# The last gated update of a four-layer network, moved from a stage of its own into the batches of the state-space stage

## Chip, core and metric

The kernel runs on one core of one Trainium2 chip. The core has five engines with queues of their own: TensorE (PE in the profile; PEld is its weight load), VectorE (DVE), ScalarE (ACT), GpSimd (POOL) and SyncE (SP), which here only issues transfers. The metric is the device time of one execution in microseconds, and the median over runs.

## What is computed

The network has four layers over x, 8 batches of 512 tokens with 128 channels. Each layer adds a branch, gated by another:

```python
    xn = _layernorm(x, axis=-1)
    s = _L3_attn_ref(xn, ...)             # a state-space layer, 4 heads
    g = _silu(_L3_ffn_ref(xn, ...))       # its gate; ends in gelu(l2norm(z @ Wff))
    x = x + s * g
    return x
```

The state-space branch ends with

```python
        y = (y_intra + y_inter).reshape(b, L, NHEADS, HEADDIM)
        y = y + D[None, None, :, None] * x
        y = y * jax.nn.silu(z)
        return y.reshape(b, L, D_INNER) @ W_out
```

## The kernel before

All activations lie transposed in SBUF, channels on the 128 partitions and the 4096 tokens along the free axis, in four tiles of 128x4096 f32 that live from start to end: X (the residual), XN (its norm), SX (the branch s) and GX (the gate before its Silu). The program is a row of stages. A stage is a block in which each engine runs its own instruction list, written out by hand in Python; the lists meet only through semaphores. At a stage's end all engines meet in a barrier, then GpSimd clears the stage's semaphores, one range for each call of `sems`, each followed by another barrier (lines 35 and 36).

The last two stages matter here. `ssm_phase` takes the state-space layer batch by batch, one turn for each of 8 batches. In a turn, TensorE projects XN into PSUM banks, VectorE makes the angles and their remainder (L3360 to L3378), ScalarE makes the gates of z (`gate`, L3241), roots, sine and cosine; VectorE normalises the keys and queries (L3388, L3390) and takes 1 from the cosine (L3394); then for each of 4 heads TensorE spreads the sine and cosine (L3170), VectorE rotates (L3406, L3408, `prepare`) and takes a minimum for the decay (L3418), ScalarE adds biases (L3266) and makes the decays (L3291, L3293), GpSimd adds the rotated halves (L3313) and weighs the diagonal blocks (L3337), TensorE multiplies keys and queries (L3181), VectorE weighs them (L3429, L3432) and TensorE sums up (L3193). GpSimd's `steps` (L3323, L3329) make twelve products and sums on 128x512 at the start of a turn. At the end of a turn VectorE multiplies with the gate of z (L3451), and TensorE projects with W_out into bank 7 (`out`, L3147) in the turn after. ScalarE's `finish` (L3237) copies bank 7 to SX. Its semaphore `s` tells TensorE that bank 7 may be used for the angles of a later batch. SP loads two rows of the decay into SBUF for each batch, dtb and ellb (L3100, L3105), and the ellb loads of a batch wait for the decays of the batch before.

`update_phase` then runs over all 4096 tokens in 4 parts of 1024: ScalarE makes the Silu of GX in place (L3655), VectorE the product with SX (L3662) and the sum with X (L3664), SP stores X to the output (L3671).

Of the kernel before, what the change touches and what calls it, by code (L numbers as in the profile page):

```python
# [12 lines left out]
ALU = mybir.AluOpType  # L13
ACT = mybir.ActivationFunctionType
AX = mybir.AxisListType

B, T, C = 8, 512, 128
NT = B * T
# [3048 lines left out]
            sp.wait_ge(P["stored"], 32)  # L3067


def ssm_phase(nc, K):  # L3070


    XN, SX, cst, W, Rd, COL = K["XN"], K["SX"], K["cst"], K["w3a"], K["Rd"], K["COL"]
    H = 4
    TWO_PI_HI, TWO_PI_LO = 6.28125, float(2 * np.pi - 6.28125)
    MAGIC = 1.5 * 2.0 ** 23
    Q_, K_ = 0, 1
    with ExitStack() as ctx:
        S = sems(nc, ctx, "ss", "dx bcps ang pj2 xt sq ms std rs norm at th n n1 c1 c2 clamp "
                 "sin abs cos cosm turn yz sps s z0 z0sb z1 z1sb")  # L3080
        R = sems(nc, ctx, "ssr", "dt", 2)
        HD = sems(nc, ctx, "sh", "ell cps b0 t2 turned qk low dec m1 m2 dm a y", H)
        ps = ctx.enter_context(nc.psum_tensor("ss_ps", [128, 8, T], F32))
# [9 lines left out]

        @block.sync
        def _(sp):
            for i in range(B):
                if i >= 2:
                    sp.wait_ge(S["at"], i - 1)
                for h in range(H):
                    sp.dma_start(dtb[32 * h:32 * h + 32, i % 2, :], Rd[0, i * H + h:i * H + h + 1, :].to_broadcast([32, T])  # L3100
                                 ).then_inc(R["dt"][i % 2], 16)
                for h in range(H):
                    sp.wait_ge(HD["dec"][h], i)
                    sp.wait_ge(HD["low"][h], i)
                    sp.dma_start(ellb[:, h, :], Rd[1, i * H + h:i * H + h + 1, :].to_broadcast([128, T])  # L3105
                                 ).then_inc(HD["ell"][h], 16)

        @block.tensor
        def _(pe):
# [122 lines left out]

        @block.scalar
        def _(act):
            def finish(i):
                act.wait_ge(S["sps"], i + 1)
                act.activation(SX[:, i * T:(i + 1) * T], ps[:, 7, :], ACT.Copy).then_inc(S["s"], 1)  # L3237

            def gate(i, n):
                act.wait_ge(S[f"z{n}"], i + 1)  # L3240
                act.activation(zs[:, i % 2, n, :], ps[:, 7, :], ACT.Silu).then_inc(S[f"z{n}sb"], 1)  # L3241

            def gates_and_roots(i):
                gate(i, 0)
                act.wait_ge(S["bcps"], i + 1)
                act.wait_ge(S["norm"], i)
                act.activation(sq[:], ps[:, 3:5, :], ACT.Square).then_inc(S["sq"], 1)
                gate(i, 1)
                act.wait_ge(S["ms"], i + 1)
                act.activation(sq[:], ps[:, 0:2, :], ACT.Ln, bias=cst("eps")).then_inc(S["std"], 1)  # L3250
                act.wait_ge(S["std"], i + 1)
                act.activation(sq[:], sq[:], ACT.Exp, scale=-0.5).then_inc(S["rs"], 1)
                act.wait_ge(S["clamp"], i + 1)
                now = th[:]
                act.activation(now[:, 2, :], now[:, 0, :], ACT.Sin).then_inc(S["sin"], 1)
                act.activation(now[:, 1, :], now[:, 0, :], ACT.Abs).then_inc(S["abs"], 1)
                act.wait_ge(S["abs"], i + 1)
                act.activation(now[:, 1, :], now[:, 1, :], ACT.Sin, scale=-1.0, bias=cst("halfpi")).then_inc(S["cos"], 1)

            def turn(i):  # L3260
                def biased(h):

                    if h:
                        act.wait_ge(HD["t2"][h - 1], i + 1)
                    for n in range(2):
                        last = act.activation(tb[:, n, :], bc[:, n, :], ACT.Identity,  # L3266
                                              bias=W("bc_b")[:, n * H + h:n * H + h + 1])
                    last.then_inc(HD["b0"][h], 1)

                act.wait_ge(S["norm"], i + 1)  # L3270
                biased(0)
                act.wait_ge(S["pj2"], i + 1)
                act.wait_ge(HD["y"][H - 1], i)
                act.activation(xt[:].rearrange("p j f -> p (j f)"), ps[:, 5:7, :].rearrange("p n t -> p (n t)"),
                               ACT.Copy).then_inc(S["xt"], 1)
                if i:
                    finish(i - 1)

                act.activation(table[:, i:i + 1], cst("eps"), ACT.Exp)
                for h in range(H):  # L3280
                    if h + 1 < H:
                        biased(h + 1)

                    act.wait_ge(HD["ell"][h], 16 * (i + 1))
                    act.wait_ge(HD["low"][h], i + 1)
                    act.wait_ge(HD["y"][h], i)
                    for jk in range(NB):
                        at, n = KEYS_AT[jk], T - 128 * jk
                        g, o = at // T, at % T
                        fall = COL[:, 3, jk, i * H + h:i * H + h + 1]  # L3290
                        last = act.activation(dec[:, h, at:at + 128], low[:, h % 2, jk, :], ACT.Exp, bias=fall)  # L3291
                        if n > 128:
                            act.activation(dec[:, h, at + 128:at + n], ellb[:, h, (jk + 1) * 128:T], ACT.Exp,  # L3293
                                           bias=fall)
                    last.then_inc(HD["dec"][h], 1)
                if i + 1 < B:
                    gates_and_roots(i + 1)

            gates_and_roots(0)
            for i in range(B):  # L3300
                turn(i)
            finish(B - 1)

        @block.gpsimd
        def _(g):
# [46 lines left out]
        def _(v):  # L3352
# [11 lines left out]
            def one_turn(i):  # L3364
# [13 lines left out]
                v.tensor_scalar(now[:, 0, :], now[:, 0, :], 3.1415925, -3.1415925, ALU.min,  # L3378
                                ALU.max).then_inc(S["clamp"], 1)

            add_angles(0)
            one_turn(0)
            for i in range(B):
# [8 lines left out]
                last.then_inc(S["norm"], 1)  # L3392
                v.wait_ge(S["cos"], i + 1)
                v.tensor_scalar(th[:, 1, :], th[:, 1, :], 1.0, None, ALU.subtract).then_inc(S["cosm"], 1)  # L3394
                v.wait_ge(S["norm"], i + 1)

                def prepare(h):
# [51 lines left out]
                v.wait_ge(S["sps"], i)  # L3449
                v.wait_ge(S["z1sb"], i + 1)  # L3450
                v.tensor_tensor(y[:], ps[:, 5:7, :], zs[:, i % 2], ALU.mult).then_inc(S["yz"], 1)  # L3451


def rows_at(places, n):
# [184 lines left out]
    return get  # L3639


def update_phase(nc, K, layer, out):

    X, SX, GX = K["X"], K["SX"], K["GX"]
    PARTS = 4
    N = NT // PARTS
    with ExitStack() as ctx:
        S = sems(nc, ctx, f"u{layer}", "gate prod added stored", 1)
        block = ctx.enter_context(nc.Block())

        @block.scalar
        def _(act):
            for n in range(PARTS):
                p = slice(n * N, (n + 1) * N)
                act.activation(GX[:, p], GX[:, p], ACT.Silu).then_inc(S["gate"], 1)  # L3655

        @block.vector
        def _(v):
            for n in range(PARTS):
                p = slice(n * N, (n + 1) * N)  # L3660
                v.wait_ge(S["gate"], n + 1)
                v.tensor_tensor(SX[:, p], SX[:, p], GX[:, p], ALU.mult).then_inc(S["prod"], 1)  # L3662
                v.wait_ge(S["prod"], n + 1)
                v.tensor_tensor(X[:, p], X[:, p], SX[:, p], ALU.add).then_inc(S["added"], 1)  # L3664

        @block.sync
        def _(sp):
            for n in range(PARTS):
                p = slice(n * N, (n + 1) * N)
                sp.wait_ge(S["added"], n + 1)  # L3670
                sp.dma_start(out[:, p], X[:, p]).then_inc(S["stored"], 16)  # L3671
            sp.wait_ge(S["stored"], 16 * PARTS)


def zero_phase(nc, zero):
    with nc.Block() as block:
        @block.vector
# [4 lines left out]
def network(nc, A, out, places):  # L3682

    with ExitStack() as ctx:
        K = {"A": A}
# [67 lines left out]
        with ExitStack() as layer:  # L3753
            last = weights(layer, "w3a")
            scratch("Rd", [2, B * 4, T], F32)
            tile(layer, "COL", [128, 4, NB, B * 4], F32)
            branch = layer.enter_context(ExitStack())
            third = [weights(branch, "w3"), last]
            stacks = branch.enter_context(ExitStack())
            tile(stacks, "VA", [128, NT // 128, 16, 9], F32, "3")  # L3760
            tile(stacks, "qs", [128, 2, GH, T], BF16)
            tile(stacks, "ks", [128, 2, GH, T], BF16)
            norm_and_split_phase(nc, K, "s3", K["w3"], gated=True, qscale=float(1 / np.sqrt(C)), stacks=(K["qs"], K["ks"]),
                                 loads=third)
            column_attention_phase(nc, K)
            stacks.close()
            l2_gelu_and_rows_phase(nc, K, [weights(branch, "w3r")])
            branch.close()
            ssm_phase(nc, K)
        update_phase(nc, K, "3", out)  # L3770


# [27 lines left out]
```

## Time and profile before

| | us |
|---|---|
| median of 3 runs | 3205.24 |
| lowest and highest run | 3196.32, 3207.53 |
| profiled execution | 3220.01 |
| its span, first to last instruction | 3218.3 |
| busy in the span: PE, DVE, ACT, POOL | 2404.4, 2274.9, 1679.2, 947.1 |

The profile is of one execution. Times in it count from the start of its span. "L3394" is line 3394 of the kernel before. Idle time of an engine is shown with the engine whose work ended it. The state-space stage begins at about 2859 us and the update stage at 3202.8, so the change touches only the last tenth of the span.

### The profile page before, as it was taken

The numbers are of one execution on the slowest core, as the hardware profiler recorded it, in microseconds if no ns is written. First come the engines' busy times: TensorE is split into PE (matmuls) and PEld (weight loads), VectorE is DVE, ScalarE is ACT, GpSimd is POOL, SyncE is SP. The second block draws the span as 40 slices with busy tenths as digits, with TensorE's granted clock in tenths as the row PEclk, the third lists the DMA queues.
The fourth block names the chain that finished last, engine by engine and source line by source line (L and its number), as shares of the span: only waits on it lengthen the run. The fifth ranks groups of instructions, "written<-read, shape, count | busy, mean of one in ns | idle before, by whom it ended". The sixth has DMA issues, their size and how long they took to land. (4 is left out here: it accounts for less than half of the span.)

```text
span 3218.3 us, 38510 instructions
## 1 busy us (share of the span) xinstructions
PE 2404.4 (75%) x10040; PEld 1016.8 (32%) x10040; DVE 2274.9 (71%) x5999; ACT 1679.2 (52%) x3012; POOL 947.1 (29%) x986
## 2 busy tenths in 40 slices
PE   7655355443686999777999978877878888868886
PEld 2111144342242433333333323222332111224443
DVE  6999399999575665454655555557848999757776
ACT  3444134231463666552212117664658999777775
POOL 0222465653044554311000014320002000028885
PEclk8777555555797999988999988888998999989998
DMA  3111664521465555323001104320003112101110
GB/s 119 52 52 52 152 115 89 93 34 17 123 210 118 117 121 112 79 103 81 28 30 30 30 15 85 76 46 0 1 15 110 45 43 45 28 28 33 33 33 34
DMA packets 346550, 211.34 MB, mean 66 GB/s; under 512 B 160456, under 2 KB 330360, under 8 KB 345848
## 3 DMA queue, kind: packets, MB, share of 16 engines
q1 hardware_dynamic: 309760, 191.98, 22.7%
q0 software_dynamic: 19712, 14.96, 3.6%
q10 hardware_dynamic: 16896, 2.36, 0.5%
q8 instruction: 67, 1.10, 0.1%
q14 instruction: 115, 0.94, 0.1%
HBM read 136.18 MB, written 62.52 MB: 62 GB/s over the span
## 5 line engine op out<-in xcount | busy, mean ns | idle before, releaser
L2875 ACT ACTIVATE ca_pw<-ca_ps,ca_mx 128x512 f32<-128x512 f32 x512 | 342.8, 931 | 9.9 <-DVE ca_mx L2911 9.9
L2749 DVE CUSTOM_DVE_ANT_0 mx_sums<-mx_ps,w_w2f 128x512 f32<-128x512 f32 (+3 forms) x512 | 220.4, 486 | 155.2 <-PE mx_ps L2727 155.2
L2911 DVE TENSOR_REDUCE ca_mx<-ca_ps 128x1 f32<-128x512 f32 x512 | 311.1, 673 | 1.4 <-PE ca_ps L2841 1.4
L2706 PE MATMUL gm_ps<-gm_h,w_w2f 128*128 128x512 f32 x512 | 245.4, 612 | 0.0
L2875 ACT ACTIVATION_READ_ACCUMULATOR ca_pw<-ca_ps,ca_mx 128x1 f32 x512 | 230.6, 450 | 0.0
L2841 PE MATMUL ca_ps<-qs,ks 128*128 128x512 bf16 x512 | 177.0, 399 | 49.4 <-ACT ca_pw L2875 31.5
L2457 ACT ACTIVATE ta_pw<-ta_ps,w_cst 128x1280 f32<-128x1280 f32 x128 | 168.0, 1322 | 47.5 <-PE ta_ps L2339 41.0
L2180 ACT ACTIVATE at_pw<-at_ps 128x1280 f32<-128x1280 f32 x128 | 154.8, 1236 | 71.1 <-PE at_ps L2145 70.8
L2781 ACT ACTIVATE gm_h<-gm_ps,w_w2f 128x512 f32<-128x512 f32 x64 | 44.0, 688 | 253.1 <-PE gm_ps L2706 253.1
L2595 DVE TENSOR_TENSOR ta_pw<-ta_pw,w_cst 128x384 f32<-128x384 f32 x128 | 70.6, 551 | 131.7 <-ACT ta_pw L2457 103.8
L2503 POOL DMA_INDIRECT Acc<-XN,f_idx x64 | 105.7, 1651 | 162.1 <-DVE XN L2566 147.5
L563 PE MATMUL ex_hps<-ex_xgt,ex_w 128*128 128x128 f32 x384 | 90.7, 410 | 73.6 <-ACT ex_xgt L676 62.2
L2194 POOL MEMSET at_qs<- 128x2048 bf16 x4 | 7.0, 1805 | 457.0 <-POOLq L36 457.0
L2852 PE MATMUL ca_o<-ca_pw,ca_vs 128*32 128x512 f32 x1024 | 138.3, 616 | 2.1 <-POOL ca_vs L2886 2.1
L2210 DVE TENSOR_TENSOR at_pw<-at_pw,w_cb_f 128x384 f32<-128x384 f32 x128 | 69.6, 548 | 82.3 <-ACT at_pw L2180 82.3
L555 PE MATMUL ex_tps<-w_cst,ex_xg 128*128 128x128 f32 x48 | 19.7, 411 | 140.9 <-DMA ex_xg<-Xt,ex_idx 140.9
L2841 PEld LDWEIGHTS ca_ps<-qs,ks 128*128 128x128 bf16 x512 | 40.1, 97 | 252.6 <-ACT ca_pw L2875 215.6
L2706 PEld LDWEIGHTS gm_ps<-gm_h,w_w2f 128*128 128x128 f32 x512 | 89.3, 189 | 91.7 <-issue 91.7
L2886 POOL TENSOR_TENSOR ca_vs<-VA,ca_rz 128x64 f32<-128x64 f32 x64 | 19.1, 298 | 331.9 <-DVE ca_rz L2898 331.9
L2159 PE MATMUL at_o<-at_pw,at_va 128*32 128x512 f32 (+3 forms) x1024 | 96.5, 475 | 25.3 <-issue 24.3
L2202 POOL TENSOR_SCALAR_AFFINE_SELECT at_pw<-at_pw 128x128 f32<-128x128 f32 x128 | 72.5, 566 | 134.5 <-ACT at_pw L2180 134.5
L595 DVE TENSOR_TENSOR rs_yp<-rs_bank,rs_lay 128x64 f32<-128x64 f32 x512 | 109.1, 214 | 2.3
(573 smaller groups left out, 6386.3 us busy)
## 6 DMA issues: line engine op xcount, KB each, us to landing
Pd<-s_p SPq DMA_DIRECT2D x64, 384.0 KB
ex_w<-e_w SPq DMA_DIRECT2D x48, 256.0 KB
ta_qs<-Pd SPq DMA_DIRECT2D x192, 64.0 KB
ta_ks<-Pd SPq DMA_DIRECT2D x192, 64.0 KB
Qd<-rp_q SPq DMA_DIRECT2D x4, 2048.0 KB, 10.0
ss_ellb<-Rd SPq DMA_DIRECT2D x32, 256.0 KB, 3.3
mx_qs<-Pd SPq DMA_DIRECT2D x192, 32.0 KB
mx_ks<-Pd SPq DMA_DIRECT2D x192, 32.0 KB
```

Source lines behind the costliest of these rows:

```text
L563: last = pe.matmul(hps[:, e % EG, s, :], w1[:, e, s, :], xgt[:, e, :], start=True, stop=True)
L595: return v.tensor_tensor(yp[:, m % 2, half], st[:, m % 2], lay[:, a, m, RR + half, :].unsqueeze(1).to_broadcast([128, N, N]), ALU.mult)
L2159: last = pe.matmul(O[32 * a:32 * a + 32, G % 2, jk * 128:T], va[:, jk, G % GROUPS * GH + a].rearrange("p d x -> p (d x)"), pw[:, (GH * G + ...
L2180: act.activation(pw[:, s % BUF, 0:SPAN], ps[:, s % 2, 0:SPAN], ACT.Exp, scale=float(1 / np.sqrt(D))).then_inc(S["power"], 1)
L2457: act.activation(pw[:, s % BUF, 0:SPAN], ps[:, s % 2, 0:SPAN], ACT.Square, scale=0.25 * 0.5 ** 0.5, bias=cst("rhalf")).then_inc(S["power"], 1)
L2503: g.indirect_dma_start(Acc, bass.IndirectOffsetOnAxis(ap=idx[:, u // 2, at:at + 1], axis=0), y[:, u % 2, c, :], None, compute_op=ALU.add). ...
L2706: last = pe.matmul(mps[:, f, :], W(("h1", "h2")[n - 2])[:, j * 512 + f * 128:j * 512 + (f + 1) * 128], src[:, j, :], start=(j == 0), stop= ...
L2749: last = v.tensor_tensor_reduce(out=sums[:, u, at:at + n], in0=ps[:, u, at:at + n], in1=K["w2f"]("down")[:, T - n:T], scale=-1.0, scalar=3 ...
L2841: pe.matmul(ps[:, q % BANKS, :], ks[:, G % 2, h % GH, jk * 128:(jk + 1) * 128], qs[:, G % 2, h % GH, :], start=True, stop=True).then_inc(S ...
L2852: last = pe.matmul(O[32 * a:32 * a + M, G % 2, :], vs[:, h % BUF, jk, :], pw[:, h % BUF, jk, :], start=False, stop=(a == GH - 1 and jk == ...
L2875: act.activation(pw[:, h % BUF, jk, :], ps[:, (h * NB + jk) % BANKS, :], ACT.Exp, bias=mx[:, h % H, jk:jk + 1], accum_out=z[:, h % H, jk:j ...
L2911: v.tensor_reduce(mx[:, h % H, jk:jk + 1], ps[:, q % BANKS, :], AX.X, ALU.max, negate=True).then_inc(S["top"], 1)
```

## The change

`update_phase` and its call are taken out. `ssm_phase` gets the output as an argument and does the update for each batch itself:

- ScalarE: `block_gate(i)` makes the Silu of batch i's part of GX, just ahead of the two gates of z of the same batch; `finish`, the copy of bank 7, is taken out.
- VectorE: a new `finish(i)` multiplies bank 7 with GX into SX and then adds SX to X. It stands in the turn after its batch's, behind the subtraction from the cosine and ahead of head 0; for the last batch it stands at the end of the list. The semaphore `s` is now counted by its product.
- SP: `store(i)` stores 128x512 of X. In the turn's list it stands behind the ellb loads, two batches late; the last two stand at the end.

```diff
-def ssm_phase(nc, K):
+def ssm_phase(nc, K, out_to):
         @block.sync
         def _(sp):
+            def store(i):
+                sp.wait_ge(S["sum"], i + 1)
+                sp.dma_start(out_to[:, i * T:(i + 1) * T], X[:, i * T:(i + 1) * T]).then_inc(S["stored"], 16)
+
             for i in range(B):
...
+                if i >= 2:
+                    store(i - 2)
+            store(B - 2)
+            store(B - 1)
+            sp.wait_ge(S["stored"], 16 * B)
...
         @block.scalar
         def _(act):
-            def finish(i):
-                act.wait_ge(S["sps"], i + 1)
-                act.activation(SX[:, i * T:(i + 1) * T], ps[:, 7, :], ACT.Copy).then_inc(S["s"], 1)
+            def block_gate(i):
+                act.activation(GX[:, i * T:(i + 1) * T], GX[:, i * T:(i + 1) * T], ACT.Silu).then_inc(S["gx"], 1)
...
             def gates_and_roots(i):
+                block_gate(i)
                 gate(i, 0)
...
-                if i:
-                    finish(i - 1)
...
-            finish(B - 1)
...
+            def finish(i):
+                here = slice(i * T, (i + 1) * T)
+                v.wait_ge(S["sps"], i + 1)
+                v.wait_ge(S["gx"], i + 1)
+                v.tensor_tensor(SX[:, here], ps[:, 7, :], GX[:, here], ALU.mult).then_inc(S["s"], 1)
+                v.wait_ge(S["s"], i + 1)
+                v.tensor_tensor(X[:, here], X[:, here], SX[:, here], ALU.add).then_inc(S["sum"], 1)
...
                 v.tensor_scalar(th[:, 1, :], th[:, 1, :], 1.0, None, ALU.subtract).then_inc(S["cosm"], 1)
+                if i:
+                    finish(i - 1)
                 v.wait_ge(S["norm"], i + 1)
...
+            finish(B - 1)
...
-            ssm_phase(nc, K)
-        update_phase(nc, K, "3", out)
+            ssm_phase(nc, K, out)
```

VectorE's list at the start of the last turn reads, before (ss_bc and ss_rot are the normalised keys and queries, ss_th the angles, ss_t head 0's rotation, ss_low its minimum):

```order
L3390 SCALAR_TENSOR_TENSOR ss_rot<-ss_ps,w_w3a,ss_sq 128x512
L3394 TENSOR_SCALAR ss_th<-ss_th 128x512
L3406 SCALAR_TENSOR_TENSOR ss_t<-ss_ps,ss_tb 128x512
L3408 SCALAR_TENSOR_TENSOR ss_t<-ss_rot,w_w3a,ss_ps 128x512
L3406 SCALAR_TENSOR_TENSOR ss_t<-ss_ps,ss_tb 128x512
```

and after the change, with the lines of the changed kernel, where L3408 is the subtraction and L3422 the first instruction of head 0:

```order
L3404 SCALAR_TENSOR_TENSOR ss_rot<-ss_ps,w_w3a,ss_sq 128x512
L3408 TENSOR_SCALAR ss_th<-ss_th 128x512
L3391 TENSOR_TENSOR SX<-ss_ps,GX 128x512
L3393 TENSOR_TENSOR X<-X,SX 128x512
L3422 SCALAR_TENSOR_TENSOR ss_t<-ss_ps,ss_tb 128x512
L3424 SCALAR_TENSOR_TENSOR ss_t<-ss_rot,w_w3a,ss_ps 128x512
```

Two instructions came in between the subtraction and head 0. SP's list at its end reads, before and then after:

```order
L3100 DMA ss_dtb<-Rd 32x512 x4
L3105 DMA ss_ellb<-Rd 128x512 x4
L3078 UNCONDITIONAL_BRANCH
L3666 UNCONDITIONAL_BRANCH
L3671 DMA out<-X 128x1024 x4
```

```order
L3098 DMA out<-X 128x512
L3104 DMA ss_dtb<-Rd 32x512 x4
L3109 DMA ss_ellb<-Rd 128x512 x4
L3098 DMA out<-X 128x512 x3
L3078 UNCONDITIONAL_BRANCH
```

The four stores of 1024 tokens became eight of 512; five of them are issued between loads, and of the three in the last row only the last needs the last batch.

## Rows read from the trace of the kernel before

**Rows 1.** Busy us of each engine by stretch, with PE clock, DMA share, GB/s
```profile
3062.60:3103.10 40.50, 35.12 (x116) 16.43 (x116) 30.06 (x62) 29.08 (x52) 32.46 (x37) 1.00 0.11 33
...
3202.80:3218.30 15.50, 0.00 (x0) 0.00 (x0) 9.53 (x8) 5.18 (x5) 0.00 (x0) 0.52 0.33 135
```

**Rows 2.** Timeline of the end: start, us, engine, line, [idle before <-releaser]
```profile
3200.22 0.60 ACT L3237 ACTIVATE SX<-ss_ps 128x512 f32<-128x512 f32 x1 [13.31 <-PE ss_ps L3147]
3202.82 1.28 ACT L3655 ACT_TABLE_LOAD   x1 [2.01 <-PEq L36]
...
3205.21 1.23 DVE L3662 TENSOR_TENSOR SX<-SX,GX 128x1024 f32<-128x1024 f32 x1 [8.73 <-ACT GX L3655]
...
3213.65 1.23 DVE L3664 TENSOR_TENSOR X<-X,SX 128x1024 f32<-128x1024 f32 x1
```

**Rows 3.** Stores, GB/s of the update stage, SP's last wait, barrier after the state-space stage
```profile
L3671 SPq DMA_DIRECT2D out<-X x4: 332/335/338, 3207.7 to 3214.9; - x4
DMA to landing us min/median/max: 2.6/2.6/2.6
...
GB/s 0 0 0 0 0 0 0 0 0 0 0 0 0 0 85 402 412 412 42 0 0 412 412 412 116 0 0 338 412 412 190 0 0 275 402 423 254 0 0 0
...
L3647 SPq COMPARE_BRANCH  x1: 33/33/33, 3217.5 to 3217.5; - x1
...
L36 PEldq EVENT_SEMAPHORE  x3: 51/51/51, 3201.8 to 3202.8; - x3
```

**Rows 4.** Single lines: duration ns min/median/max, first and last start us
```profile
L3360 DVE TENSOR_TENSOR ss_th<-ss_ps,ss_dtb x8: 690/692/693, 2862.8 to 3147.0; 128x512 f32<-128x512 f32 x8
...
L3418 DVE TENSOR_TENSOR ss_low<-ss_ellb,COL x32: 680/690/714, 2883.7 to 3183.6; 128x512 f32<-128x512 f32 x32
...
L3394 DVE TENSOR_SCALAR ss_th<-ss_th x8: 904/915/1214, 2876.9 to 3162.3; 128x512 f32<-128x512 f32 x8
...
L3370 DVE TENSOR_SCALAR ss_th<-ss_th x8: 427/427/428, 2865.3 to 3151.7; 128x512 f32<-128x512 f32 x8
...
L3313 POOL TENSOR_TENSOR ss_kq<-ss_t x64: 1261/1274/1662, 2883.9 to 3185.9; 128x512 f32<-128x512 f32 x64
```

**Rows 5.** Timeline of the last turn, around the place of the change
```profile
3151.70 0.60 ACT L3241 ACTIVATE ss_zs<-ss_ps 128x512 f32<-128x512 f32 x1 [4.02 <-PE ss_ps L3111]
...
3161.09 1.88 PE L3147 MATMUL ss_ps<-ss_y,w_w3a 128*128 128x512 f32 x4
...
3162.28 0.92 DVE L3394 TENSOR_SCALAR ss_th<-ss_th 128x512 f32<-128x512 f32 x1
...
3162.99 1.33 POOL L3329 TENSOR_TENSOR ss_mm<-ss_mm,ss_own 128x512 f32<-128x512 f32 x1
...
3164.28 1.04 POOL L3323 TENSOR_TENSOR ss_mm<-w_cst,COL 128x512 f32<-128x512 f32 x1
...
3165.35 0.69 DVE L3406 SCALAR_TENSOR_TENSOR ss_t<-ss_ps,ss_tb 128x512 f32<-128x512 f32 x1 [2.16 <-PE ss_ps L3170]
...
3167.87 0.68 DVE L3418 TENSOR_TENSOR ss_low<-ss_ellb,COL 128x512 f32<-128x512 f32 x1
3167.99 1.33 ACT L3266 ACTIVATE ss_tb<-ss_bc,w_w3a 128x512 f32<-128x512 f32 x2 [1.35 <-DVE ss_t L3408]
...
3168.03 2.88 POOL L3313 TENSOR_TENSOR ss_kq<-ss_t 128x512 f32<-128x512 f32 x2 [0.35 <-DVE ss_t L3408]
...
3170.96 2.42 PE L3181 MATMUL ss_ps<-ss_kq 128*128 128x512 f32 x8 [0.97 <-POOL ss_kq L3313]
...
3171.83 2.15 POOL L3337 TENSOR_TENSOR ss_dec<-ss_dec,ss_mm 128x128 f32<-128x128 f32 x4 [0.92 <-ACT ss_dec L3291]
...
3174.08 0.29 DVE L3429 TENSOR_TENSOR ss_dec<-ss_ps,ss_dec 128x128 f32<-128x128 f32 x1 [0.83 <-POOL ss_dec L3337]
```

**Rows 6.** SP's queue: the dt loads and the next ellb loads
```profile
3106.25 1.81 SPq L3100 DMA_DIRECT2D ss_dtb<-Rd  x4
3131.17 15.56 SPq L3105 DMA_DIRECT2D ss_ellb<-Rd  x4
```

More of the change, by code:

```diff
@@ L3067, in _ @@
             sp.wait_ge(P["stored"], 32)
-def ssm_phase(nc, K):
+def ssm_phase(nc, K, out_to):
     XN, SX, cst, W, Rd, COL = K["XN"], K["SX"], K["cst"], K["w3a"], K["Rd"], K["COL"]
+    X, GX = K["X"], K["GX"]
     H = 4
@@ L3079, in ssm_phase @@
         S = sems(nc, ctx, "ss", "dx bcps ang pj2 xt sq ms std rs norm at th n n1 c1 c2 clamp "
-                 "sin abs cos cosm turn yz sps s z0 z0sb z1 z1sb")
+                 "sin abs cos cosm turn yz sps s gx sum stored z0 z0sb z1 z1sb")
         R = sems(nc, ctx, "ssr", "dt", 2)
@@ L3639, in view @@
     return get
[L3642 to L3672, printed above, removed]
 def zero_phase(nc, zero):
```

## The prediction, on record before the changed kernel ran

> **What bounds the kernel now.** I read the page first, then the busy time by stretch, then the timeline of the end, then one turn of the state-space stage instruction by instruction. One turn is one batch of 512 tokens, and there are eight.
>
> The busy times show two kinds of stretch at the end of the program. In a turn of the state-space stage no engine is full: of 40.5 us TensorE works 35.1, GpSimd 32.5, VectorE 30.1, ScalarE 29.1 [rows 1]. The turn is held by hand-overs between them, so an instruction added to VectorE costs nothing while it lies inside a wait, and its full length where it does not. The last stretch, from 3202.80 to 3218.30, is the update stage alone: TensorE and GpSimd do nothing, VectorE is busy 9.5 us of 15.5 [rows 1]. It begins when everything else has ended, so every microsecond of it is on the path: a load of the Silu table, the first Silu, then four pairs of product and sum, each pair releasing one store [rows 2].
>
> **What is removed.** The update stage goes: the table load at 3202.82, the wait of VectorE for the first 128x1024 Silu until 3205.21, eight VectorE instructions back to back until 3213.65 + 1.23 = 3214.88 [rows 2], and the last store, issued at 3214.9 and landed 2.6 us later. SP goes on at 3217.5, and the span closes 0.8 us later, at 3218.3 [rows 3]. ScalarE's copy of the last bank, 0.60 us from 3200.22, goes too [rows 2].
>
> **What stands at the end instead.** TensorE's last projection, which released that copy at 3200.22, now releases VectorE's product. The sum, in steps:
> - product of a PSUM bank with the gate, 128x512: 0.69, as the product of a bank with dt of the same size [rows 4]; to 3200.91
> - sum of two SBUF operands, 128x512: 0.69, as the minimum of two SBUF operands [rows 4]; to 3201.60. The hand-over between them I count as nothing: the eight old instructions of 1.23 us took 9.67 us from the first start to the last end [rows 2]
> - store issued 0.02 later (3214.88 to 3214.9 before) at 3201.62; it landed 2.6 after its issue with 512 KB. This one has 256 KB. The old stores moved their bytes at 412 GB/s [rows 3], so 256 KB less is 0.6 us less. Bounds 2.0 and 2.6; I take the middle, 2.3: 3203.92
> - the end of the stage. The update stage had one group of semaphores to clear, the state-space stage has three, each followed by a barrier. Its last work ended at 3200.82 [rows 2] and the last event of its third barrier came at 3202.8 [rows 3]: 2.0 us, against the update stage's 0.8. Those 2.0 now close the span, at 3205.9.
>
> That is 3218.3 - 3205.9 = 12.4 us off the span; with the store at its bounds 12.1 to 12.7.
>
> **What is added inside the turns.** Seven times, per turn:
> - ScalarE, one Silu of 128x512 ahead of the first gate. The gate, the same function on the same shape, takes 0.60, and ScalarE sits idle 4.02 us in front of it, between the load of the table and TensorE's projection [rows 5]. Cost 0; without that cover, 0.6 a turn.
> - ScalarE loses its copy of the bank (0.60, as at the end). The next piece that others wait for is the bias at 3167.99, and before it ScalarE idled 1.35 us for VectorE [rows 5]. So the relief turns into a longer wait: 0.
> - VectorE, product and sum (1.38 us) between the subtraction at 3162.28 and the first instruction of head 0 at 3165.35. VectorE idles 2.16 us there, for TensorE's spread. The bank it needs is ready at 3161.09 + 1.88 = 3162.97, before the subtraction ends at 3163.20 [rows 5]. So the pair would run to 3164.58 and leave 0.77. Queued behind it are the rotation of head 0 and its minimum, for which GpSimd, ScalarE and TensorE all wait.
> - SP, one store a turn behind the four loads of ellb, and two at the end. Its sum is most of a turn old, so SP does not wait. Behind it come the dt loads of a later batch and then the next ellb load, which stood 23.1 us behind the dt loads (3106.25 + 1.81 to 3131.17) [rows 6]. One issue is 0.34 us [rows 3]. Cost 0; with no such gap it would be 0.34.
>
> **Where the sum meets GpSimd.** GpSimd works through its own products all this time, and two rows show that the two engines hold each other up. The subtraction takes 0.915 us by the median and up to 1.214, where another of its form, at a moment when GpSimd rests, takes 0.427 [rows 4]. And GpSimd's first sum for head 0, which begins at 3168.03 behind VectorE's minimum of two SBUF operands at 3167.87 [rows 5], is in the group whose usual 1.274 goes up to 1.662 [rows 4]: 0.39 more. The new sum has two SBUF operands as well. It is ready at 3163.89, inside a GpSimd sum that runs to 3162.99 + 1.33 = 3164.32 [rows 5]. I let it wait to there and end at 3165.01, still 0.34 before VectorE is wanted. GpSimd's next product, begun at 3164.28, is late by 0.39 (the row just named) to 0.69 (the whole sum). GpSimd had 0.35 us idle at the end of its products [rows 5], so at worst they end at 3167.68 + 0.69 = 3168.37; VectorE's minimum then holds it for a whole 0.69, and two sums of 1.27 end at 3171.60. GpSimd's next piece began at 3171.83, for ScalarE. TensorE's products of head 0, which began at 3170.96 and took 2.42, would end at 3174.07 in place of 3173.38, and VectorE took them at 3174.08, waiting for GpSimd [rows 5]. Even the worst of it just fits. I take 0, with bounds of 0 and 0.5 us a turn, since nothing is left over at the end of that sum.
>
> The Trainium skill (SBUF — State Buffer, section "SBUF: two separate sides") says that VectorE and GpSimd share one pair of ports under an exclusive lock, which a VectorE instruction with two SBUF inputs also takes against a GpSimd instruction that reads SBUF, and that whoever starts first keeps it to its end. The two rows agree. By the rule as by the rows the sum waits for the GpSimd instruction in flight, and the 12.4 us stand; the rule would cost time only if GpSimd's following instruction got the lock first, which is the slower rival below.
>
> **The sum.** The profiled execution took 3220.01 us with its span of 3218.3; it becomes 3207.6. It lay 14.8 us above the median of 3205.24, so I carry the difference over: 3205.24 - 12.4 = 3192.8, or 0.39% less. The three runs spread over 11.2 us. About 0.5%, 16 us, is what a measurement of this kernel can tell from no change, and my forecast lies inside it.
>
> **Rivals.**
> - *The turns get a little longer.* GpSimd's slack is used up, and each of seven turns grows by 0.5 us: 3.5, so 3196.3. For it: the sum above leaves 0.01 us at its worst. Against: it piles the upper bounds.
> - *The sum waits behind all of GpSimd's products (slower).* If GpSimd's instructions, issued back to back, keep the ports until its queue runs dry at 3167.68, VectorE's sum ends at 3168.37 and head 0 begins there in place of 3165.35: 3.0 us a turn, seven times 21.1, less 12.4: 3213.9, above before. It decides from 1.8 us a turn on. Against it: in eight turns the subtraction never took more than 1.214, less than one GpSimd instruction of waiting [rows 4].
> - *ScalarE's relief counts.* Had the copy's 0.60 us been on the turn's path, seven of them give 4.2 more: 3188.6. Against: the 1.35 us idle behind it.
> - *The stores don't leave the end.* If those of the turns queued up, the last would land late, up to the 7.5 us that four old issues took [rows 2, 3] after 3201.6: 5 us of the gain gone, 3198. Against: a store every turn on DMA engines that are 0.11 busy [rows 1].
>
> **Chances.** Forecast 0.63; turns a little longer 0.13; slower rival 0.07; ScalarE's relief 0.07; stores 0.02; something I don't see 0.08. The forecast's own range, from the bounds of the sum and the spread of medians, is 3186 to 3199. Cut to 8 in 10 with the others, the range is 3183 to 3204: it takes in the slightly longer turns and the relief, and leaves out the slower rival. The spread of medians puts about a quarter of the forecast beyond 16 us (0.16), relief adds 0.05, the unseen 0.04: faster 0.25. Slower by over 16 us needs 4.1 us a turn; with the unseen 0.05. The rest, 0.70, is within 0.5%.
>
> **What would show it.** In the profile after: the span ends near 3206; VectorE's eight products take 0.69 each; the sums take about 1.1 in the turns, 0.4 of it waiting, and 0.69 at the end; VectorE's idle time before head 0 falls from 2.16 to about 0.35; the subtractions stay as far apart as now (2876.9 to 3162.3 for eight, 40.8 us a turn) [rows 4]; ScalarE's 4.02 us idle falls to 3.4; the last store lands 2.0 to 2.6 us after its issue, and 2.0 us follow. The prediction is wrong if the turns change by more than 0.2 us, if a sum takes over 2 us, or if the end behind the last landing is much over 2.0.

## The result and the profile after

| | before, us | after, us |
|---|---|---|
| median | 3203.93 (12 runs) | 3194.77 (12 runs) |
| lowest and highest | 3196.32, 3211.95 | 3187.86, 3197.55 |
| profiled execution | 3220.01 | 3194.88 |
| its span | 3218.3 | 3193.2 |

The ratio is 0.9970, with a 95% interval of 0.9959 to 0.9980: 9.6 us less, between 6.4 and 13. The changed kernel is faster by a little: the interval leaves out no change, and the gain is less than the 0.5% named ahead. The two profiled spans differ by 25 us, far more than the medians. The profiles have to say what of that is the change.

The end of the program comes first: VectorE, TensorE and SP in the profile after, timeline, against [rows 2].

```profile
3184.29 1.23 DVE L3467 TENSOR_TENSOR ss_y<-ss_ps,ss_zs 128x1024 f32<-128x1024 f32 x1 [2.56 <-PE ss_ps L3202]
3185.57 1.98 PE L3156 MATMUL ss_ps<-ss_y,w_w3a 128*128 128x512 f32 x4 [1.32 <-DVE ss_y L3467]
3187.59 0.69 DVE L3391 TENSOR_TENSOR SX<-ss_ps,GX 128x512 f32<-128x512 f32 x1 [2.08 <-PE ss_ps L3156]
3188.31 0.69 DVE L3393 TENSOR_TENSOR X<-X,SX 128x512 f32<-128x512 f32 x1
...
3189.03 0.33 SPq L3098 DMA_DIRECT2D out<-X  x1
```

The product stands where ScalarE's copy stood, product and sum take 0.69 each, and the store is issued at once. SP's own row then shows when it went on, against [rows 3]:

```profile
L3078 SPq COMPARE_BRANCH  x1: 33/33/33, 3191.1 to 3191.1; - x1
```

So the store landed 2.1 us after its issue, and 2.1 us later the span ended, at 3193.2. From the last projection's end to the span's end it takes 5.6 us, where the prediction had 5.7 (3200.22 to 3205.9) and before took 18.1 (3200.22 to 3218.3).

Next the turn, in the same profile, against [rows 5]: VectorE, GpSimd, ScalarE and TensorE around the place of the change.

```profile
3141.73 0.60 ACT L3249 ACTIVATE ss_zs<-ss_ps 128x512 f32<-128x512 f32 x1 [3.38 <-PE ss_ps L3120]
...
3152.31 0.91 DVE L3408 TENSOR_SCALAR ss_th<-ss_th 128x512 f32<-128x512 f32 x1
...
3153.01 1.33 POOL L3335 TENSOR_TENSOR ss_mm<-ss_mm,ss_own 128x512 f32<-128x512 f32 x1
3153.14 0.68 DVE L3391 TENSOR_TENSOR SX<-ss_ps,GX 128x512 f32<-128x512 f32 x1
...
3153.85 1.05 DVE L3393 TENSOR_TENSOR X<-X,SX 128x512 f32<-128x512 f32 x1
...
3154.31 1.50 POOL L3329 TENSOR_TENSOR ss_mm<-w_cst,COL 128x512 f32<-128x512 f32 x1
...
3155.37 0.69 DVE L3422 SCALAR_TENSOR_TENSOR ss_t<-ss_ps,ss_tb 128x512 f32<-128x512 f32 x1 [0.47 <-PE ss_ps L3179]
...
3158.01 1.33 ACT L3275 ACTIVATE ss_tb<-ss_bc,w_w3a 128x512 f32<-128x512 f32 x2 [1.83 <-DVE ss_t L3424]
...
3158.12 2.95 POOL L3319 TENSOR_TENSOR ss_kq<-ss_t 128x512 f32<-128x512 f32 x2
...
3161.12 2.42 PE L3190 MATMUL ss_ps<-ss_kq 128*128 128x512 f32 x8 [1.10 <-POOL ss_kq L3319]
...
3161.85 2.15 POOL L3343 TENSOR_TENSOR ss_dec<-ss_dec,ss_mm 128x128 f32<-128x128 f32 x4 [0.79 <-ACT ss_dec L3298]
```

Each idle time took up what was put into it or out of it. ScalarE's 4.02 us ahead of the gate became 3.38. VectorE's 2.16 ahead of head 0 became 0.47, and head 0 still waits for TensorE. ScalarE, rid of its copy, waits 1.83 us for head 0 in place of 1.35. The sum takes 1.05 us here and 0.69 at the end, where GpSimd rests: the 0.36 is waiting for GpSimd's sum, which ends at 3154.34. GpSimd's next product takes 1.50 where it took 1.04 [rows 5], so 0.46 went the other way. That used up GpSimd's slack: the 0.35 us it had idle in front of head 0 [rows 5] is gone, and TensorE's products of head 0 start 3.11 us behind the bias where they started 2.97 behind it. GpSimd's next piece waits for ScalarE all the same, 0.79 us in place of 0.92, and starts 3.84 us behind the bias in both. So the delay ends there. The length of the turns is in one row, the product at each turn's end, its first and last start: before (the kernel once more, below) and after.

```profile
L3451 DVE TENSOR_TENSOR ss_y<-ss_ps,ss_zs x8: 1223/1225/1225, 2899.5 to 3179.3; 128x1024 f32<-128x1024 f32 x8
```

```profile
L3467 DVE TENSOR_TENSOR ss_y<-ss_ps,ss_zs x8: 1224/1224/1225, 2904.5 to 3184.3; 128x1024 f32<-128x1024 f32 x8
```

Seven intervals are 279.8 us in each, and the first and the last subtraction, which the prediction had named, are 284.8 us apart in both (2862.5 to 3147.3, and 2867.5 to 3152.3). The work in the turns costs nothing. In the first profile of the kernel before the same row has 280.9 us; 1.0 of the 1.1 more are sixteen slow matmuls, shown below.

```profile
L3451 DVE TENSOR_TENSOR ss_y<-ss_ps,ss_zs x8: 1224/1225/1225, 2914.4 to 3195.3; 128x1024 f32<-128x1024 f32 x8
```

What is left of the 25 us lies outside the change. The state-space stage began at 2859.52 before and at 2849.78 after, 9.7 us that the stages in front of it took less, where both kernels are the same. And TensorE's granted clock: before, in the last five microseconds of projections and after, over the same work (busy us of each engine, then PE clock, DMA share, GB/s).

```profile
3195.00:3200.00 5.00, 3.68 (x7) 1.18 (x4) 1.23 (x1) 0.00 (x0) 0.00 (x0) 0.51 0.00 0
```

```profile
3180.00:3185.00 5.00, 2.37 (x16) 1.26 (x16) 2.44 (x7) 0.00 (x0) 0.00 (x0) 1.00 0.00 0
3185.00:3188.00 3.00, 1.98 (x4) 0.68 (x4) 0.92 (x2) 0.00 (x0) 0.00 (x0) 1.00 0.00 0
```

The matmuls themselves, in the first profile before:

```profile
3191.86 3.36 PE L3193 MATMUL ss_ps<-ss_dec,ss_xt 128*64 128x512 f32 x16 [2.24 <-DVE ss_dec L3429]
3196.53 3.65 PE L3147 MATMUL ss_ps<-ss_y,w_w3a 128*128 128x512 f32 x4 [1.32 <-DVE ss_y L3451]
```

At a clock of 0.51 (1.2 of 2.4 GHz) the last four matmuls took 3.65 us, at 1.00 they took 1.98, and the sixteen ahead of them 3.36 and 2.37: 2.7 us. With 12.5 and 9.7 that makes 24.9 of the 25 us.

### The profile page after: what moved, and what is told of

It reads as the page before. It is cut to its first block and busy times, and to the rows that moved or that the text cites. A ratio compares the mean times of both kernels' runs of the same rounds, so it can differ in the third digit from the quotient of the medians.

```text
span 3193.2 us, 38410 instructions
## 1 busy us (share of the span) xinstructions
PE 2380.0 (75%) x9949; PEld 1013.5 (32%) x10040; DVE 2278.3 (71%) x6007; ACT 1674.6 (52%) x3007; POOL 947.8 (30%) x986
## 5 line engine op out<-in xcount | busy, mean ns | idle before, releaser
L2841 PE MATMUL ca_ps<-qs,ks 128*128 128x512 bf16 x482 | 167.3, 396 | 53.8 <-ACT ca_pw L2875 35.8
```

Source lines behind the costliest of these rows:

```text
L2841: pe.matmul(ps[:, q % BANKS, :], ks[:, G % 2, h % GH, jk * 128:(jk + 1) * 128], qs[:, G % 2, h % GH, :], start=True, stop=True).then_inc(S ...
```

## The experiments

"Stage to end" is the time from the first dt load of the state-space stage to the end of the span, in the profile of each kernel; it leaves out all stages where the kernels are the same. Ratios are to the kernel before, timed on the same chip.

| kernel | ratio, 95% interval | stage begins | stage to end | PE clock at the end |
|---|---|---|---|---|
| before | | 2859.52 | 358.8 | low |
| before again | 0.9998, 0.9982 to 1.0014 | 2844.80 | 355.9 | high |
| changed | 0.9970, 0.9959 to 0.9980 | 2849.78 | 343.4 | high |
| changed again | 0.9969, 0.9947 to 0.9991 | 2850.33 | 342.6 | high |
| changed, third | 0.9959, 0.9943 to 0.9974 | 2845.65 | 343.2 | high |
| update left out | 0.9955, 0.9939 to 0.9971 | 2845.43 | 340.1 | high |
| second sum in the turns | 0.9978, 0.9962 to 0.9994 | 2847.90 | 350.1 | high |
| gates in the turns alone | 0.9994, 0.9982 to 1.0005 | 2850.05 | 356.4 | low |
| product left in the bank | 0.9959, 0.9945 to 0.9974 | 2844.84 | 342.7 | high |
| the same, again | 0.9964, 0.9952 to 0.9977 | 2845.53 | 342.6 | high |
| and cosine on ScalarE | 0.9948, 0.9928 to 0.9968 | 2847.72 | 340.1 | high |
| and one clear per stage | 0.9903, 0.9887 to 0.9919 | 2831.74 | 339.2 | high |

### The kernel before, and the changed kernel, once more

No edit.

> The kernel before, once more, unchanged. Theory A: the change itself is worth 12.3 us (end of the program 15.4 us shorter in the two profiles, of which 2.7 us are TensorE's clock in the last projections and not the change), and what the profiles differ by elsewhere (9.7 us before the state-space stage) is the difference of one execution from another. Then this run gives a ratio of 1.000 to the kernel before within about 0.003, its profile may end the stretch before the state-space stage anywhere between 2849 and 2860 us, and from the stage's first load to the end of the span it takes 356 us (clock high at the end) or 359 us (clock low). Theory B: the profile of before was typical and the state-space stage starts at 2859 to 2860 us in each execution of it; then 2859 us here.

> The changed kernel, once more, unchanged. Theory A: ratio 0.996 (12.3 us of 3204), interval about 0.995 to 0.998; stage to end of span 343.4 us with TensorE's clock high in the last projections or 346 us with it low; start of the stage anywhere between 2849 and 2860 us. Theory C: 9 us is all the change gives, because something costs 3 us in executions; then 0.997 again, and the profile shows turns longer than 40.5 us or an end longer than 5.6 us behind the last bank product. Theory D: the change keeps TensorE's clock up at the end; then the last projection takes 1.98 us again and 3.6 us in the kernel before.

The same code began the stage 14.7 us earlier than in its first profile, and held the high clock at the end. This is its last projection:

```profile
3180.62 1.98 PE L3147 MATMUL ss_ps<-ss_y,w_w3a 128*128 128x512 f32 x4 [1.32 <-DVE ss_y L3451]
```

Theories B and D fall with it: the kernel before has neither the late start nor the low clock in each execution. At the same clock the stage to the end is 355.9 against 343.4 and 342.6: 12.5 and 13.3 us, for 12.4 forecast. The 0.8 between the two changed ones is the first turn. Counted from the first of the products at the turns' ends, which leaves that turn out, the rest takes 301.2 us before (2899.5 to 3200.7) and 288.7 and 288.6 after: 12.5 and 12.6 less. The ratio of the second comparison, 0.9969, did not decide between A and C.

The 14.7 us ahead of the stage, in two executions of the same code, are not all of one kind. These are two stretches of it (busy us of PE, PEld, DVE, ACT and POOL, then clock, DMA share, GB/s), first before, then before again:

```profile
991.71:1371.00 379.29, 328.18 (x2189) 140.20 (x2190) 217.92 (x470) 224.79 (x243) 174.46 (x130) 0.95 0.55 116
1476.03:1925.83 449.80, 423.87 (x1242) 165.78 (x1240) 263.51 (x1076) 86.43 (x112) 7.87 (x5) 0.96 0.10 28
```

```profile
991.46:1362.80 371.34, 326.46 (x2188) 139.63 (x2189) 216.78 (x469) 224.47 (x243) 173.29 (x130) 0.96 0.58 118
1466.06:1912.19 446.13, 419.94 (x1241) 165.27 (x1240) 263.77 (x1076) 85.84 (x111) 8.11 (x5) 0.97 0.10 28
```

The second stretch is 3.7 us longer, and TensorE is busy 3.9 us longer in it at a lower granted clock; another stretch, from 2168.6, is 3.4 us longer in the same way (228.77 against 225.35 us, TensorE busy 178.15 against 174.02, clock 0.87 against 0.90). In the first stretch, 8.0 us longer, TensorE's work grew by 1.7 us alone, and the rest is waiting whose cause stays open.

### The whole update left out

```diff
+                sp.dma_start(out_to[:, i * T:(i + 1) * T], X[:, i * T:(i + 1) * T]).then_inc(S["stored"], 16)
+            sp.wait_ge(S["stored"], 16 * B)
...
-            ssm_phase(nc, K)
-        update_phase(nc, K, "3", out)
+            ssm_phase(nc, K, out)
```

> The kernel before with the whole update left out: no Silu of the gate, no product, no sum; X is stored as it stands, one batch a turn, behind the ellb loads. ScalarE's copy of the bank stays. It is the most that taking the stage away can give. By the trace of before the span ends 2.0 us after ScalarE's last copy: 3202.8 in place of 3218.3, 15.5 us less, ratio 0.9952. The changed kernel puts back 0.69 + 0.69 + 2.3 us at the end less the copy's 0.6, so 3.1 us less gain than this one, if nothing is paid in the turns (theory A). If the work in the turns costs 0.4 us each (theory C), the changed kernel is 6 us behind this one. Turns here 40.5 us.

The stage to the end is 340.1: 15.8 us less than before at the same clock (15.5 expected), and 2.5 to 3.3 us less than the changed kernel (3.1 expected by A, 6 by C). So the changed kernel pays for its last product, sum and store, and for nothing in the turns. The ratio agrees: 0.9955 is 14.4 us. What this kernel leaves out is the whole of the update, so it is a bound and does not compute the network.

### A second sum in each turn

```diff
                 v.tensor_tensor(X[:, here], X[:, here], SX[:, here], ALU.add).then_inc(S["sum"], 1)
+                if i < B - 1:
+                    v.tensor_tensor(spare[:], SX[:, here], GX[:, here], ALU.add)
```

> The changed kernel with a second sum of two SBUF operands behind each of the seven in the turns (it goes to a scratch tile; the last batch has none). VectorE has 0.47 us left in front of head 0, and a further sum takes 0.69 alone or about 1.05 beside GpSimd. Theory A (the work in the turns is free only because it lies inside VectorE's 2.16 us wait): head 0 starts 0.2 to 0.6 us later, and each of seven turns grows by 0.2 to 0.6 us, 1.5 to 4 us in all; with GpSimd held a second time, up to 0.4 more a turn. Rival: other waits in the turn (GpSimd 0.92 us, ScalarE 1.35 us) take that up too, and the turns stay at 40.5.

The row of the products at the turns' ends, and the last turn's timeline (VectorE, then GpSimd, then TensorE):

```profile
L3469 DVE TENSOR_TENSOR ss_y<-ss_ps,ss_zs x8: 1224/1224/1226, 2902.3 to 3189.1; 128x1024 f32<-128x1024 f32 x8
```

```profile
3157.81 1.04 DVE L3393 TENSOR_TENSOR X<-X,SX 128x512 f32<-128x512 f32 x1
3158.78 1.53 DVE L3395 TENSOR_TENSOR ss_spare<-SX,GX 128x512 f32<-128x512 f32 x1
3160.23 0.68 DVE L3424 SCALAR_TENSOR_TENSOR ss_t<-ss_ps,ss_tb 128x512 f32<-128x512 f32 x1
...
3158.26 1.49 POOL L3329 TENSOR_TENSOR ss_mm<-w_cst,COL 128x512 f32<-128x512 f32 x1
3159.72 1.49 POOL L3329 TENSOR_TENSOR ss_own<-w_cst,COL 128x512 f32<-128x512 f32 x1
3162.89 2.89 POOL L3319 TENSOR_TENSOR ss_kq<-ss_t 128x512 f32<-128x512 f32 x2 [0.34 <-DVE ss_t L3426]
...
3157.28 1.95 PE L3179 MATMUL ss_ps<-ss_th,w_cst 128*128 128x512 f32 x4 [0.31 <-issue]
```

Seven intervals are 286.8 us, 1.0 us a turn more, the top of what was expected (0.2 to 0.6, and up to 0.4 for GpSimd). TensorE's spread ended at 3159.23; head 0 began at 3160.23 and had no idle time ahead of it. So the wait in front of head 0 is on the turn's path, and what does not fit into it is paid in full. The second sum took 1.53 us, 0.84 of it waiting for a whole GpSimd product, and each VectorE sum made one GpSimd product 0.45 longer. GpSimd itself still waited 0.34 us for head 0, so the 1.0 us is VectorE's own lateness (the 0.2 to 0.6 forecast for it was too low) and not GpSimd's. The rival, that other waits take it up, fell.

### The gates in the turns, and nothing else

```diff
             def gates_and_roots(i):
+                act.activation(GX[:, i * T:(i + 1) * T], GX[:, i * T:(i + 1) * T], ACT.Silu).then_inc(S["gx"], 1)
                 gate(i, 0)
...
-        @block.scalar
-        def _(act):
...
-                v.wait_ge(S["gate"], n + 1)
```

The update stage keeps its products, sums and stores, and loses its ScalarE part.

> The kernel before with one part of the change alone: the Silu of the gate is made in the turns, ahead of the gates of z; the update stage stays, without its ScalarE part. From the trace of before, the update stage's first product then need not wait for the table load and the first Silu (3202.82 to 3205.21) and starts about 2.4 us earlier. Stage to end of span 353.5 us (355.9 in the repeated kernel before, clock high at the end), 2.4 us less; ratio 0.9993, not to be told from 1. Theory A (Silu in the turns is free): turns 40.5 us. Rival (the Silu is paid): 0.6 us a turn more, and the whole is 1.8 us slower than before instead.

Here the clock fell at the end, so it is to be held against the first profile of before: 356.4 against 358.8, 2.4 us less as forecast; the seven intervals are 280.7 us against 280.9. The ratio, 0.9994, can't tell it from no change. The update stage's first product, against that of [rows 2], now starts as soon as the barrier is over, 2.65 us behind ScalarE's last copy at 3190.70 in place of 4.99:

```profile
3193.35 1.23 DVE L3657 TENSOR_TENSOR SX<-SX,GX 128x1024 f32<-128x1024 f32 x1 [6.45 <-PEq L36]
```

The Silu in the turns is free, and it is worth 2.4 of the 12.4 us. The rest is taken to be the products, sums and stores that left the stage; they were not moved by themselves.

### The product left in the bank

The edit is to the changed kernel. TensorE now has to wait for the sum before it uses the bank again.

```diff
-                    pe.wait_ge(S["s"], i - 1)
+                    pe.wait_ge(S["sum"], i - 1)
...
-                v.tensor_tensor(SX[:, here], ps[:, 7, :], GX[:, here], ALU.mult).then_inc(S["s"], 1)
+                v.tensor_tensor(ps[:, 7, :], ps[:, 7, :], GX[:, here], ALU.mult).then_inc(S["s"], 1)
                 v.wait_ge(S["s"], i + 1)
-                v.tensor_tensor(X[:, here], X[:, here], SX[:, here], ALU.add).then_inc(S["sum"], 1)
+                v.tensor_tensor(X[:, here], ps[:, 7, :], X[:, here], ALU.add).then_inc(S["sum"], 1)
```

> The changed kernel with the product left in PSUM bank 7 and the sum taken from there, so that neither VectorE instruction has two SBUF operands; TensorE may reuse the bank only after the sum. Theory of the shared port: the sum takes 0.69 us in place of 1.05, VectorE's idle time before head 0 is 0.8 in place of 0.47, GpSimd's product beside it takes 1.05 in place of 1.50, and ScalarE, TensorE and the turns (40.5 us) stay as they are, since nothing of that was on the path; stage to end of span 342.6 to 343.4, ratio to the changed kernel 1.000. Rival (VectorE's sum is slow for another reason, such as the hand-over behind the product): it stays at 1.05.

The sum over all eight batches, and GpSimd's products beside it (ns, min/median/max):

```profile
L3393 DVE TENSOR_TENSOR X<-ss_ps,X x8: 691/692/692, 2905.0 to 3182.6; 128x512 f32<-128x512 f32 x8
```

```profile
L3329 POOL TENSOR_TENSOR ss_mm<-w_cst,COL x32: 1034/1044/1227, 2853.0 to 3148.6; 128x512 f32<-128x512 f32 x32
```

And the last turn:

```profile
3148.60 1.05 POOL L3329 TENSOR_TENSOR ss_mm<-w_cst,COL 128x512 f32<-128x512 f32 x1
3149.67 0.69 DVE L3422 SCALAR_TENSOR_TENSOR ss_t<-ss_ps,ss_tb 128x512 f32<-128x512 f32 x1 [0.82 <-PE ss_ps L3179]
```

With one of the two operands in PSUM the sum takes 0.69 in every turn, and GpSimd's product behind it 1.05 in place of 1.50; the longest of the 32 took 1.23, as in the kernel before. The hand-over behind the product, the rival, is still there, and the sum is fast. VectorE's idle time ahead of head 0 was 0.82. The slowing is that of two SBUF operands beside GpSimd, as the Trainium skill has it for the shared ports (SBUF — State Buffer, section "SBUF: two separate sides"). Stage to end 342.7: nothing of it was on the path.

### The changed kernel a third time, next to that one

> The changed kernel a third time, for the size alone. The profiles of four kernels agree on 12.5 to 13.3 us for the change within the state-space stage and behind it, at the same clock; the medians of two comparisons said 9.6 and 9.9 us, with intervals that reach 13 and 17. Theory A (the profiles are right, the medians scatter by some 4 us): ratio 0.9960, and the kernel with the bank product, whose profile is as long, came out at 0.9959 already. Theory C (3 us are lost in executions that no profile shows): 0.9970 again.

> The kernel with the product left in the bank, a second time, next to the changed kernel on the same chip. Its stage was 342.66 us long against 343.42 and 342.57 of the changed kernel. Theory A: the same ratio as the changed kernel's within 0.001, 0.996. Rival: the freed port pays where it does not show in one profile, and this one is 3 us ahead of the changed kernel, 0.996 against 0.997, as in the first comparisons.

The changed kernel came out at 0.9959, 13 us, and the bank's version at 0.9964. Their stages to the end are 343.2 and 342.6. Over three comparisons the changed kernel gives 9.6, 9.9 and 13 us; 12.4 lies in each of the three intervals, and no profile shows the loss of theory C. The scatter of the medians is enough to account for what separated the first result from the forecast. It does not prove that nothing is lost: weighted by their intervals the three together give about 10.6 us, with an error of 1.3 (an estimate from the ratios in the table), so one or two microseconds lost in executions without a profile are not excluded.

### The cosine on ScalarE

The edit is to the kernel with the product left in the bank.

```diff
+                act.wait_ge(S["cos"], i + 1)
+                act.activation(now[:, 1, :], now[:, 1, :], ACT.Identity, bias=cst("mone")).then_inc(S["cosm"], 1)
...
-                v.wait_ge(S["cos"], i + 1)
-                v.tensor_scalar(th[:, 1, :], th[:, 1, :], 1.0, None, ALU.subtract).then_inc(S["cosm"], 1)
```

> The kernel with the product in the bank, and the subtraction from the cosine moved from VectorE to ScalarE (a bias of -1 behind the sine table). On VectorE it takes 0.91 us because GpSimd holds it up, and TensorE's spread waits for it: 3163.20 to 3163.30 in before. On ScalarE it would end about 0.62 us behind the cosine, at about 3162.75, and TensorE's last projection, which ends at 3162.97, is then what the spread waits for. So 0.3 us a turn for eight turns, 2.4 us; up to 3.6 if the projection too is done earlier. Rival: ScalarE's bias for head 0 and copy of x come 0.6 us later and something behind them waits, and the turns stay at 40.5 or grow.

The spread follows the projection without the 0.3 us gap, in the last turn's timeline of TensorE:

```profile
3146.05 1.88 PE L3156 MATMUL ss_ps<-ss_y,w_w3a 128*128 128x512 f32 x4
3147.93 1.95 PE L3179 MATMUL ss_ps<-ss_th,w_cst 128*128 128x512 f32 x4
```

The products at the turns' ends go from 2901.4 to 3178.9, 277.5 us for seven intervals: 0.33 us a turn. Stage to end 340.1, 2.6 us less; 2.4 were expected.

### One clear for each stage

The edit is to the kernel of the last section. All groups of a stage go into one list, which is cleared once.

```diff
-    ctx.callback(clear, nc, [s for lane in made.values() for s in lane])
+    held = getattr(ctx, "held", None)
+    if held is None:
+        ctx.held = held = []
+        ctx.callback(clear, nc, held)
+    held.extend(s for lane in made.values() for s in lane)
```

> The kernel with the product in the bank and the cosine on ScalarE, and in every stage of the program all groups of semaphores cleared together, so one barrier at a stage's end for the two to six before. In the trace of before there are 59 clears, in the state-space stage three of them take 1.8 us with their barriers, 0.6 each. There are about 20 stages, so about 38 clears fewer: 38 x 0.5 to 0.6 us is 19 to 23 us, on top of the 12.4 us of the change and the 2.4 of the cosine. At the end of the program 0.8 us in place of 2.0 behind the last landing. Forecast 3204 - 12.4 - 2.4 - 20 = 3169 us, ratio 0.989. Rival: the clears of one stage lie beside work of another engine or cost less than 0.2 us without their own barrier; then 3180 or more.

Clears, in the changed kernel and in this one:

```profile
L35 POOLq EVENT_SEMAPHORE_RANGE_CLEAR  x58: 44/69/742, 43.6 to 3192.7; - x58
```

```profile
L39 POOLq EVENT_SEMAPHORE_RANGE_CLEAR  x16: 110/197/853, 43.5 to 3170.1; - x16
```

The last three clears of the changed kernel, then SP's row at the end of this one:

```profile
L35 POOLq EVENT_SEMAPHORE_RANGE_CLEAR  x3: 45/200/308, 3191.6 to 3192.7; - x3
```

```profile
L3082 SPq COMPARE_BRANCH  x1: 33/33/33, 3169.5 to 3169.5; - x1
L39 POOLq EVENT_SEMAPHORE_RANGE_CLEAR  x1: 500/500/500, 3170.1 to 3170.1; - x1
```

The median is 3174.29, the ratio 0.9903: faster than all the others of this study. Against the cosine's version the median is 15 us less for 42 clears fewer, 0.36 each. The medians are of four and five runs and scatter by some 3 us, so the 15 is good to about 5. The forecast was 20, from 38 clears of 0.5 to 0.6: the count was too low and the price too high. The end of the program shows why. The span, 3170.9, closes 1.4 us behind SP's row (0.8 forecast) where it took 2.1: 0.7 us for two clears fewer, 0.35 each. The three clears took 0.55 us together and the merged one takes 0.50, so what is saved is the rest of each round, its drains and its barrier. How the rest of the 15 us is spread over the other stages stays open.

## Why the prediction was right, and where its sizes were off

- *The removed stage and the new end.* Forecast 12.4 us, 12.1 to 12.7. The profiles at the same clock give 12.5, 12.7 and 13.3, the last with a first turn that was 0.8 us shorter. Product and sum were 0.69 and 0.69 as read; the landing of 256 KB was 2.1 inside the bounds 2.0 to 2.6, 0.2 below the value taken; the three clears took 2.1 for 2.0.
- *ScalarE's Silu, free.* Shown twice: by the idle time, 4.02 to 3.38, and by the kernel with that part alone, whose stage to end is 2.4 us shorter and not longer.
- *ScalarE's relief, worth nothing.* The idle time behind it grew from 1.35 to 1.83, and the turns kept their length.
- *VectorE's pair inside the wait.* Right: 0.47 us stayed, for 0.34 forecast. The second sum shows that it was near the edge: the next 0.69 us cost 1.0 a turn.
- *GpSimd.* The sum waited for one GpSimd instruction and no more, and GpSimd's product was late by 0.46, inside 0.39 to 0.69. The slower rival, waiting behind all its products, never showed: 1.05 us was the longest of eight sums. With two sums in a row the wait was still one product (1.53). GpSimd's slack was as thin as the sum said: its 0.35 us went, and TensorE's products of head 0 came 0.14 later, which GpSimd's wait for ScalarE (0.92, then 0.79) took up.
- *SP's stores.* They cost nothing: seven turns take 279.8 us without them (before) and with them (after).
- *The carried-over difference.* This is where the numbers were coarse. For the profiled execution I wrote 3207.6, and it took 3194.88: I took its 14.8 us over the median for something that stays with a profile. It was one execution's own, 2.7 us of TensorE's clock at the end and the rest ahead of the stage, where the same code began the stage at 2844.80 and at 2859.52. The median, forecast at 3192.8, came out at 3194.77, and the first comparison's gain of 9.6 is 2.8 below the forecast; the repeats, at 9.9 and 13, allow scatter as the reason and do not prove it. The 0.5% that I took for the least that can be told from no change was too coarse: the interval reached 0.1% to either side.

What stays open is the low clock at the end. It came in two of the three profiles that have an update stage (before; gates alone), and in none of the other nine, which is too few to tie it to the stage or to rule that out. Of the 14.7 us ahead of the stage some 7 go with TensorE's clock, and the other 8 lie in one stretch, mostly as waiting that is not explained.

## What to carry to other kernels

A stage in which most engines stand idle is worth its whole length, less what has to follow the last batch (18.1 us against 5.6 here), and its work is free in the stage before wherever an engine waits for longer than the work takes; read that wait in the timeline of one turn and keep to it, since what goes beyond it is paid in every turn where the engine's next piece is on the turn's path, as it was here. Compare profiles over the stretch that the change touches and at the same granted clock: over the whole span two executions of one kernel differed by more than the change was worth. Count barriers too: merging the groups of semaphores that are cleared at the end of a stage gave about 15 us, as much as the change itself or a little more.

## What the hardware showed

- VectorE and GpSimd hold each other up until the instruction in flight has ended: a sum of two SBUF operands took 0.69 us alone, 1.05 and 1.53 beside GpSimd, where it ended 0.56 us behind GpSimd's instruction both times, and cost GpSimd's next one 0.45 each time. It never waited for a second one, though GpSimd's came back to back. With one operand in PSUM it took 0.69 beside GpSimd, and GpSimd's took 1.05.
- A clear with its barrier is worth about 0.36 us when merged into another (15 us, good to some 5, for 42; 0.7 us for two at the program's end); the clear of all the state-space stage's semaphores took 0.50 us by itself.
- A store of 256 KB landed 2.1 us after its issue, one of 512 KB 2.6 us.
- Without any change in the code, the stages ahead of the one studied ended 14.7 us apart in two executions, 8.0 of it in one stretch of waiting where TensorE's work grew by 1.7 us.
